# Values put on partitions by transfers in place of TensorE transposes, with page fetches moved up and the prologue reordered

## The diff under test

- Values are no longer transposed. ScalarE copies a gathered group of value pages (`lay_v`, two copies of half a group) into one of two buffers in the order offset, head, dimension, and the sync engine's queue issues eight SBUF-to-SBUF transfers a group (`spread`), each of 11 partitions to 88, which put a key on each partition. `attend` reads that buffer. `turn_v`, `keep_v` and VectorE's value transposes go.
- Keys are numbered in another order (two halves of 88: offsets 0 to 7 of all slots, then 8 to 15), in the constants and in the scores' operand. VectorE's key transpose covers all four heads of half the offsets.
- GpSimd asks for cached pages of keys and values together on even tiles, and for the new ones on odd tiles. The wait that stood ahead of the probability transposes moves into `score`.
- In the prologue the fetches of base pages (`get_base`) move ahead of all writes of new rows, five query rotations instead of two stand ahead of the first `lay_back`, and the read-back and store of values go to ScalarE's queue.

```diff
-    key_slot, key_off = np.arange(KEYS) // BLOCK, np.arange(KEYS) % BLOCK
+    key = np.arange(KEYS)
+    key_slot, key_off = key % CH // OFFS, OFFS * (key // CH) + key % OFFS
...
-        VT = [region(14336, BW), region(6144, BW)]
+        V_LAID = [region(14336, BW), region(2048, BW)]
...
-        VR = [region(25088 + 1024 * i, 1024) for i in range(2)]
+        VR = [region(6144, BW), region(25088, BW)]
...
-            for kv in range(2):
-                for j in ORDER:
-                    sp.dma_start(MERGE[j]...[:, :, TOK * kv:TOK * (kv + 1)],
-                                 pages[j][:, :, TOK * kv:TOK * (kv + 1)]).then_inc(rows_back[kv][j], 16)
-            for i, (kv, j) in enumerate(LAYS):
+            for j in ORDER:
+                sp.dma_start(*read_back(j, 0)).then_inc(rows_back[0][j], 16)
+            for i, j in enumerate(ORDER):
                 sp.wait_ge(laid, i + 1)
-                sp.dma_start(upd[kv][P * j:P * (j + 1), :], BASE[j][kv]).then_inc((upd_k_stored, upd_v_stored)[kv][j], 16)
+                sp.dma_start(upd[0][P * j:P * (j + 1), :], BASE[j][0]).then_inc(upd_k_stored[j], 16)
...
+            def spread(g, p):
+                sp.wait_ge(v_laid, 2 * g + 2)
+                if not isinstance(g, int) or g >= 2:
+                    sp.wait_ge(summed_o, 4 * g - 4)
+                for b2 in range(2):
+                    for rg in range(TPS):
+                        first = T * rg + PADDED * b2
+                        to = 1024 * b2 + 2 * P * rg
+                        sp.dma_start(VR[p][0:CH, to:to + 2 * P], V_LAID[p][first:first + SLOTS, :]).then_inc(v_spread[p][b2], 16)
...
+            with sp.Fori(1, NG // 2) as i:
+                for p in range(2):
+                    spread(2 * i + p, p)
+                    store(4 * i + 2 * p - 3, 1)
+                    store(4 * i + 2 * p - 2, 0)
...
+                if q == 5:
+                    pool.wait_ge(lhs_set, 1)
+                    pool.wait_ge(kept_w, 4)
+                    pool.wait_ge(tables_k, 4)
+                    pool.wait_ge(tables_q, 4)
+                    pool.wait_ge(lhs_tok_set, 1)
+                    get_base(ORDER[0])
+                if q == 6:
+                    get_base(ORDER[1])
+                    get_base(ORDER[2])
...
-            put_rows(0)
-            pool.wait_ge(lhs_set, 1)
...
-            for j in ORDER:
-                get_base(j)
-            for n in range(1, KC):
+            for n in range(KC):
                 put_rows(n)
...
             for n in range(NT - 2):
...
+                g = n // 2 + 2
+                if n % 2 == 0 and g < NG:
+                    pool.wait_ge(kt_set, n + 2)
+                    gather_cache(g, *keys[:3])
+                    pool.wait_ge(v_laid, n + 2)
+                    gather_cache(g, *values[:3])
+                if n % 2 == 1 and g < NG:
+                    gather_new(g, KG, k_in, upd[0])
+                    gather_new(g, VG, v_in, upd[1])
...
-            for n in range(2):
+            for n in range(Q_FIRST):
                 rotate_q(n)
-            for i in range(3):
+            for i in range(WR):
                 lay_back(i)
-            rotate_q(2)
+            rotate_q(Q_FIRST)
...
-                turn_args = ((VG, VT, v_in, vt_set, g, p), (KG, KT, k_in, kt_set, g + 1, 1 - p))[b2]
                 for c_ in range(2):
-                    if more:
-                        turn(*turn_args, c_)
+                    if more and c_ == 0:
+                        turn(KG, KT, k_in, kt_set, g + 1, 1 - p, b2)
...
+                if n == Q_FIRST:
+                    act.wait_ge(rows_out, 16 * NT)
+                    for j in ORDER:
+                        act.dma_start(*read_back(j, 1)).then_inc(rows_back[1][j], 16)
             root_q(QC - 1)
+            for i, j in enumerate(ORDER):
+                act.wait_ge(laid, WR + i + 1)
+                act.dma_start(upd[1][P * j:P * (j + 1), :], BASE[j][1]).then_inc(upd_v_stored[j], 16)
...
+            def lay_v(g, p, half):
+                act.wait_ge(v_in[p], 16 * (g - p) + 32)
+                if not isinstance(g, int) or g >= 2:
+                    for b2 in range(2):
+                        act.wait_ge(v_spread[p][b2], 32 * (g - p))
+                act.activation(V_LAID[p].rearrange("p (o c g d) -> p c o g d", o=OFFS, c=2, d=HD)[:, half, :, :, :],
+                               VG[p].rearrange("p (g o d) -> p o g d", g=G, d=HD)[:, OFFS * half:OFFS * (half + 1), :, :],
+                               ACT.Copy).then_inc(v_laid, 1)
...
                     exps(j, m)
-                    keep_v(j, m)
+                    if not loop and g == 0 and m < 2:
+                        lay_v(0, 0, m)
+                    if m % 4 >= 2 and (loop or g + 1 < NG):
+                        lay_v(g + 1, 1 - m // 4, m % 2)
...
+                            if g == 3 and r == 1 and (not isinstance(j, int) or j >= 3):
+                                pe.wait_ge(p_kept, j - 2)
...
-                                from_ = 512 * y + P * (2 * x + ch) + HD * (2 * c_ + r)
+                                from_ = 1024 * n2 + 2 * P * (2 * c_ + r) + P * ch + HD * (2 * y + x)
...
-                    pe.wait_ge(v_kept, j - 2 if m % 2 == 0 else j - 3)
+                    if m % 2 == 0:
+                        pe.wait_ge(v_spread[1 - m // 4][m // 2 % 2], 64 * (i + m // 4))
...
-                    turn_v((m - 1) % 8)
```

More of the change, by code:

```diff
@@ L56 @@
 CH = KEYS // 2
+OFFS = BLOCK // 2
 NW = WR * B
@@ L226, in build @@
         O_PS = [PS[2 * c_ + 1][:, 2 * KEYS:2 * KEYS + 128] for c_ in range(2)]
-        P_PS, V_PS, Y_PS = PS[4:6], PS[6], PS[7][:, 0:D]
+        P_PS, Y_PS = PS[4:6], PS[7][:, 0:D]
         consts_in, ints_in, wkv_in, wq_in, wo_in, gain_in, l0_got, l0_kept, l0_first_in, l0_in = (sem(n) for n in (
@@ L258, in build @@
         v_in = [sem(f"v_in{i}") for i in range(2)]
[L259 to L262, removed]
+        kt_set, v_laid, q_scaled, qt_set, lower_set, mask_set, repeat_set = (sem(n) for n in (
+            "kt_set", "v_laid", "q_scaled", "qt_set", "lower_set", "mask_set", "repeat_set"))
+        scored, lowest, probs, p_turned, p_kept = (sem(n) for n in (
+            "scored", "lowest", "probs", "p_turned", "p_kept"))
+        v_spread = [[sem(f"v_spread{i}{b2}") for b2 in range(2)] for i in range(2)]
         inverted, summed_o, divided, at_set, y_done, y_set = (sem(n) for n in (
@@ L272, in build @@
         QC, QN = 8, NT // 8
+        Q_FIRST = 5
         def table_parts(cos_tab, sin_tab, g0):
@@ L295, in build, with read_back @@
         LAYS = tuple((kv, j) for kv in range(2) for j in ORDER)
+        pages = new_rows.rearrange("(j b o) c -> j b o c", j=WR, b=B)
+        def read_back(j, kv):
+            part = slice(TOK * kv, TOK * (kv + 1))
+            return MERGE[j].rearrange("p (o c) -> p o c", o=BLOCK)[:, :, part], pages[j][:, :, part]
         block = ctx.enter_context(nc.Block())
@@ L330, in _, with store @@
             sp.wait_ge(rows_out, 16 * NT)
-            pages = new_rows.rearrange("(j b o) c -> j b o c", j=WR, b=B)
-            for kv in range(2):
-                for j in ORDER:
-                    sp.dma_start(MERGE[j].rearrange("p (o c) -> p o c", o=BLOCK)[:, :, TOK * kv:TOK * (kv + 1)],
-                                 pages[j][:, :, TOK * kv:TOK * (kv + 1)]).then_inc(rows_back[kv][j], 16)
-            for i, (kv, j) in enumerate(LAYS):
+            for j in ORDER:
+                sp.dma_start(*read_back(j, 0)).then_inc(rows_back[0][j], 16)
+            for i, j in enumerate(ORDER):
                 sp.wait_ge(laid, i + 1)
-                sp.dma_start(upd[kv][P * j:P * (j + 1), :], BASE[j][kv]).then_inc((upd_k_stored, upd_v_stored)[kv][j], 16)
+                sp.dma_start(upd[0][P * j:P * (j + 1), :], BASE[j][0]).then_inc(upd_k_stored[j], 16)
             out_tiles = out.rearrange("(j s) c t -> j (s c) t", s=TPS)
-            with sp.Fori(0, NG) as g:
+            def spread(g, p):
+                sp.wait_ge(v_laid, 2 * g + 2)
+                if not isinstance(g, int) or g >= 2:
+                    sp.wait_ge(summed_o, 4 * g - 4)
                 for b2 in range(2):
-                    sp.wait_ge(y_set, 2 * g + b2 + 1)
-                    sp.dma_start(out_tiles[bass.ds(2 * g + b2, 1)].rearrange("o p t -> p (o t)"),
-                                 Y[b2]).then_inc(y_sent[b2], 16)
+                    for rg in range(TPS):
+                        first = T * rg + PADDED * b2
+                        to = 1024 * b2 + 2 * P * rg
+                        sp.dma_start(VR[p][0:CH, to:to + 2 * P], V_LAID[p][first:first + SLOTS, :]).then_inc(v_spread[p][b2], 16)
+            def store(n, b2):
+                sp.wait_ge(y_set, n + 1)
+                sp.dma_start(out_tiles[bass.ds(n, 1)].rearrange("o p t -> p (o t)"), Y[b2]).then_inc(y_sent[b2], 16)
+            spread(0, 0)
+            spread(1, 1)
+            store(0, 0)
+            with sp.Fori(1, NG // 2) as i:
```

(83 more changed lines are left out.)

## The computation

```python
# B=128 sequences, T=32 tokens, D=256; H=8 heads, G=4 key groups, HD=32; pages of BLOCK=16 keys, WINDOW=128
x = x + einsum('bct,bcd->bdt', x, weights[conditions])
q, k, v = x @ Wq.T, x @ Wk.T, x @ Wv.T          # 8, 4, 4 heads of 32
q, k = rope(rms(q), pos), rope(rms(k), pos)     # pos = kv_lens[b] + t
blk = block_tables[b, pos // 16]                # page of each new token
k_blocks[blk, :, pos % 16] = k;  v_blocks[blk, :, pos % 16] = v
k_all, v_all = k_blocks[block_tables], v_blocks[block_tables]
scores = (q . k_all) * SCALE, kept where pos - 128 < key <= pos
x = x + (softmax(scores) @ v_all) @ Wo.T
```

## Where the time went without the edit

| what | value |
|---|---|
| time, median of 3 runs | 438.76 us (438.5 to 438.8) |
| profiled execution, its own time | 439.79 us |
| profiled execution, its span | 437.9 us |
| busy share of the span: PE, DVE, ACT, POOL | 79%, 79%, 62%, 52% |
| mean granted TensorE clock | 0.892 |
| DMA: bytes moved, mean rate | 63.61 MB, 145 GB/s |
| chain that ended last, by engine | PE 63%, DVE 14%, POOL 8%, issue 7%, DMA 4% |

### One profiled run, no edit

One profiled execution on the slowest core, in us unless ns is written; L12 is line 12 of the kernel. 1 busy time (PEld: TensorE's weight loads), 2 busy tenths in 40 slices (PEclk: granted clock), 3 DMA queues, 4 the chain that ended last, 5 costly groups with the idle time before them and its releaser, 6 DMA issues.

```text
span 437.9 us, 13047 instructions
## 1 busy us (share of the span) xinstructions
PE 345.4 (79%) x5032; PEld 263.8 (60%) x5032; DVE 347.6 (79%) x637; ACT 270.9 (62%) x869; POOL 226.0 (52%) x247
## 2 busy tenths in 40 slices
PE   0389989990002360699999999999999999999996
PEld 0168878870002250367777777777777777777774
DVE  3999976880038999975789898989989898989842
ACT  1257677640002242365788788888888887888882
POOL 1422428877600484454467575757666675756200
PEclk9999999996555885555899999999999999999999
DMA  5999201792299975122234433243424333342101
GB/s 181 272 340 385 97 0 60 276 356 92 92 249 290 414 273 177 30 77 67 61 109 118 132 108 115 91 135 118 117 91 125 106 110 124 92 148 70 50 25 37
DMA packets 39894, 63.61 MB, mean 145 GB/s; under 512 B 12827, under 2 KB 34235, under 8 KB 35424
## 3 DMA queue, kind: packets, MB, share of 16 engines
q0 software_dynamic: 11760, 33.16, 23.7%
q1 hardware_dynamic: 28000, 23.88, 17.7%
q10 hardware_dynamic: 112, 6.29, 4.2%
HBM read 93.08 MB, written 21.50 MB: 262 GB/s over the span
## 4 chain that ended last, share of the span: by engine, by line
PE 63%; DVE 14%; POOL 8%; issue 7%; DMA 4%; ACT 1%; SPq 1%; POOLq 0%; DVEq 0%
PE bank L1066 16%; PE bank L1032 12%; PE bank L1053 8%; PE bank L1044 8%; PE bank L1076 8%; POOL new_rows L388 6%; PE bank L1024 4%; PE bank L940 3%; DMA arena<-new_rows 2%; PE bank L935 2%; DVE arena L690 2%; DVE q_rows L679 2%; DVE arena L673 2%; DVE arena L671 2%; POOL arena L380 2%
## 5 line engine op out<-in xcount | busy, mean ns | idle before, releaser
L712 DVE STREAM_TRANSPOSE arena<-arena 128x1024 f32<-128x1024 f32 x64 | 120.6, 1890 | 0.0
L882 ACT ACTIVATE arena<-bank,arena 128x176 f32<-128x176 f32 x256 | 99.7, 405 | 9.8 <-DVE arena L720 9.8
L720 DVE TENSOR_REDUCE arena<-bank 128x2 f32<-128x352 f32 x128 | 60.0, 509 | 30.3 <-PE bank L1032 30.3
L1066 PEld LDWEIGHTS bank<-arena 88*64 88x64 f32 x2048 | 67.3, 142 | 14.6 <-issue 11.0
L1066 PE MATMUL bank<-arena 88*64 88x32 f32 x2048 | 74.5, 227 | 0.8 <-DVE arena L735 0.2
L889 ACT ACTIVATE arena<-bank 88x512 f32<-88x512 f32 x128 | 69.0, 589 | 3.1 <-PE bank L1044 3.1
L1010 PE MATMUL bank<-wq_t,q_rows 128*128 128x256 f32 x128 | 32.8, 420 | 47.7 <-ACT q_rows L848 47.6
L437 POOL TENSOR_SCALAR arena<-consts,small 128x176 f32<-128x176 f32 x32 | 29.7, 927 | 69.4 <-PE bank L1032 69.3
L895 ACT ACTIVATE arena<-bank 88x512 f32<-88x512 f32 x64 | 38.0, 594 | 40.1 <-PE bank L1053 39.7
L1010 PEld LDWEIGHTS bank<-wq_t,q_rows 128*128 128x128 f32 x128 | 26.7, 213 | 53.4 <-ACT q_rows L848 49.0
L1032 PE MATMUL bank<-arena 32*64 32x176 f32 x1024 | 57.2, 341 | 0.0
(11 more groups left out here) (137 smaller groups left out, 575.0 us busy)
## 6 DMA issues: line engine op xcount, KB each, us to landing
arena<-new_rows SPq DMA_DIRECT2D x6, 1024.0 KB, 10.8
x_res<-in_x SPq DMA_DIRECT2D x4, 1024.0 KB, 8.7
out<-arena SPq DMA_DIRECT2D x32, 128.0 KB, 1.7
updated_k<-arena SPq DMA_DIRECT2D x3, 1024.0 KB, 9.7
updated_v<-arena SPq DMA_DIRECT2D x3, 1024.0 KB, 11.8
consts<-in_consts SPq DMA_DIRECT2D x1, 885.5 KB, 5.2
l_rows<-q_rows SPq DMA_DIRECT2D x1, 512.0 KB, 3.0
new_rows<-arena,ints POOLq DMA_INDIRECT x32, 2.4
```

Source lines behind the costliest of these rows:

```text
L712: dve.transpose(turned[p][:, cols].rearrange("p (g k o) -> p g o k", g=G // 2, o=BLOCK), buf[p][:, cols].rearrange("p (g o d) -> p g o d", ...
L720: ins = dve.tensor_reduce(NMAX[m][:, 2 * r:2 * r + 2], S_PS[2 * c_ + r][:, 0:2 * KEYS].rearrange("p (y k) -> p y k", k=KEYS), AX.X, ALU.min)
L882: ins = act.activation(PR[c_][:, u, :], S_PS[2 * c_ + r][:, KEYS * y:KEYS * (y + 1)], ACT.Exp, bias=NMAX[m][:, u:u + 1], scale=-1.0, accum ...
L1066: ins = pe.matmul(O_PS[c_][64 * x:64 * (x + 1), 64 * y + HD * r:64 * y + HD * (r + 1)], PT[m % 4][0:CH, at_:at_ + 64], VR[n2][0:CH, from_: ...
```

## Forecast, written ahead of the run

TensorE was taken to set the attention loop's pace, then TensorE and ScalarE together near 3.3 us a unit. Loop 23, half-clock start 5 and prologue 10 sum to 38 us off 438.8, giving 401 us, range 388 to 415.

## On the chip

Change in run time: +4.6%.

The changed kernel takes 460.22 us (median of four runs, 457.38 to 465.11) against 438.78 us. It is slower: leaving out the run of 465.11 us, which was in a slower state than the other three, the ratio is 1.0461, 95% interval 1.0406 to 1.0516. The profiled execution took 457.38 us and has a span of 455.6 us; its mean granted clock is 0.777, against 0.892.

A forecast was written before the change was run, and what follows sets the result against it.

The forecast's parts named there:

- The loop's term: Attention loop: without value transposes a unit takes 3.4 us instead of about 3.8; over some 58 units, 23 us saved.
- The start's terms: Ahead of the loop: three query rotations moved into VectorE's gap, worth 15 us, 10 kept; first units at half clock, 5.
- the hold-up that the forecast had named: ScalarE's queue: its first reordering copy holds up the exponentials until values arrive; part of why 15 us became 10.
- The forecast's 5 us for the first units at half clock: First five or six loop units, at granted clock 0.50: the removed value transposes cost double there, so 5 us more saved.
- The way to slower: Loop: values spread too late stall ScalarE and TensorE about 5 us in each of 16 groups, 481 us; slower 0.04.

## Afterwards

### Why the prediction was wrong

It said 401 us (388 to 415), faster; measured were 460.22 us, slower by 4.6% than the kernel before.

**The main cause.** TensorE's granted clock falls to half in the attention loop. In the changed kernel its mean between 240 and 395 us is 0.78, where it was 1.00 before. With only the levels 1.00 and 0.50 that means (1 - 0.78) x 2 x 155 = 68 us at half clock, where a unit (two sequences) takes 5.66 us in place of 3.27. Those 68 us pass 12 units and cost 12 x 2.4 = 29 us; a fourth fall near 416 us lasts 17 us and costs another 7. The loop's start adds to it: between 200 and 240 us the mean clock is 0.60, and 0.90 in the changed kernel with its value transfers cut to one partition of eleven, whose clock stayed at 1.00 from 240 to 395 us; that is 24 us more at half clock, or 10 us. Why the clock rose so late there was not found. Together these are 46 of the 50 us by which the spans of these two kernels (455.6 and 405.3 us) differ. The four TensorE waits that precede the falls add up to 0.49 + 1.13 + 0.50 + 1.35 = 3.5 us.

**Where the waits come from.** Two parts of the change meet. GpSimd's fetch of new key pages and the first half of VectorE's transpose of them both moved one tile (two units) earlier, but tiles now follow each other faster (6.5 us in place of 7.5), so in the six cases with a wait VectorE came to the page 4.7 to 5.6 us after the gather was issued, where it had come 6.7 to 6.9 us after it; and the value transfers raise the DMA share from 0.38 to 0.59: a gather that landed in 5.1 us before took 6.15 us in the case shown (7.45 us at the worst), and 5.8 us (median) with the transfers cut. Behind the transpose in VectorE's queue stand the row minima, behind them ScalarE's exponentials, and behind those TensorE's product with the values (`attend`), so a page that is late enough makes TensorE wait. Putting the early half of the transpose back one tile later alone gave 417.71 us; cutting the transfers to one partition of eleven alone gave 409.6 us, with values left out; eight useless transposes a group ahead of TensorE's wait alone gave 432.3 us.

**The loop's term.** The forecast took the value transposes off TensorE and put a unit at 3.4 us, bounded by ScalarE's 3.3 us. At full clock it was 3.27 us. So the saving a unit was forecast rightly, and for the reason given: at full clock TensorE and ScalarE were busy 19.25 and 18.71 us of six units' 19.64. The step that failed is that the pace was priced at the clock of before: the sum has no term for its fall. With TensorE and ScalarE this close, a late page became a TensorE wait of 0.49 us or more in four of six cases, and a fall of the clock followed each. In the kernel before, TensorE was busy 154.20 of 155 us between 240 and 395 us, and no page was late; whether its extra work would have covered a late one was not run. In the changed kernel useless transposes did: page waits of up to 0.94 us were left there, and no TensorE wait over 0.3 us behind them.

The Trainium skill, page "TensorE: Matmul & The Clock Gate", section "HAM oscillation — how this bites in real kernels", describes a kernel whose clock drops again and again because TensorE waits on DMA; the order of events is the one seen here, a wait on data and then a fall. The section ties the fall to longer idle gaps than the 0.49 to 1.35 us that preceded it here; for this kernel the measurement decides.

**The start's terms.** The forecast gave 10 us to the three query rotations moved into VectorE's gap. They moved, and VectorE reached the first key transpose 13.5 us earlier (161.8 against 175.3 us), but the first exponential started at 181.07 against 181.92 us: worth next to nothing. The forecast saw that the values' path to memory does not shorten as much; it missed that VectorE's early transpose of the second group's keys, whose gather stands behind the values' gathers in GpSimd's queue (171.49 us against 168.62 before), would hold the first row minima. With that transpose alone put back to the second tile the first exponential came at 169.81 us. Even then the first `attend` came at 188.27 us, 3.0 us sooner than before the change (191.25; 193.69 in the changed kernel): ScalarE's first reordering copy waited 5.38 us for the value pages, the hold-up that the forecast had named, and TensorE 5.00 us for the transfers after it. The forecast's 5 us for the first units at half clock rested on that stretch staying as short as before; it ended at about 210 us before and at about 232 us in the changed kernel.

The values were not earlier for two reasons. Their stores now stand in ScalarE's queue behind the last query chunk, and begin at 157.47 us where they began at 143.75. And the read-backs of keys and values run at once from two queues, and those of the keys, which are laid first, take longer to land. Rows of the kernel after, ScalarE's queue (start, us) and the page's transfers (KB each, median us to landing):

```profile
157.47 1.84 ACTq L903 DMA_DIRECT2D updated_v<-arena  x3
```

```profile
arena<-new_rows SPq DMA_DIRECT2D x3, 1024.0 KB, 18.1
arena<-new_rows ACTq DMA_DIRECT2D x3, 1024.0 KB, 15.2
```

All rows were written 7.8 us sooner (read-backs begin at 112.45 us, 120.22 before), but a read-back takes 18.1 us to land where it took 10.8 us, and the third key page is laid at 136.89 us, after 133.92 before. The Trainium skill, page "DMA: Bandwidth & Descriptors", section "Issuing engines are not separate DMA queues", says that transfers from different engines' queues run on the same DMA engines and interleave. The trace agrees: 18.1 and 15.2 us to land from two queues at once, 10.8 us from one, and 11.0 us from one again with the late key transpose and the prologue of before put back.

**The way to slower.** The forecast's rival had values late by 5 us in each of 16 groups, about 481 us. The late buffer was the key page, the direct waits were 0.25 to 1.90 us in six of the loop's groups once the clock had risen, and the cost came through the clock. Late values did cost once the key pages no longer did: with the early transpose put back to its later place, the one fall that is left follows a TensorE wait of 0.87 us for the value transfers.

### What to carry to other kernels

When work is taken off the engine that sets the pace, and that engine is TensorE, read how close to its use each buffer arrives, and give the sum a term for the clock where a TensorE wait may appear: here waits of 0.49 to 1.35 us were followed by 14 to 27 us at half clock, in which a unit took 5.66 us and not 3.27. A transpose or copy that depends on a transfer should stand in its engine's queue behind the work that does not; here that edit alone took the kernel from 460.22 to 417.71 us. New transfers also cost landing time of the gathers beside them (5.1 us before, up to 7.45 after), so compare that time, with the slack in front of its use, before and after.

### What the runs showed of the hardware

How small a wait was followed by a fall was not expected: 0.49 and 0.50 us in the changed kernel, while a wait of 0.53 us in the kernel with the late key transpose and the prologue of before was not followed by one, so it depends on more than the wait. Coming back took long and differed: the half-clock stretches in the changed kernel's loop lasted about 14, 17, 27 and 27 us with TensorE busy throughout. At the start the clock stayed at half until about 232 us in the changed kernel although TensorE was busy without a gap from 194 us on, and rose before 210 us with the value transfers cut to one partition of eleven, where TensorE resumed at 192 us; why these differ was not found.
